# Attention kernel: the start value of the score banks comes from copies instead of matmuls, from the third cross pair on

## The chip, the cores and the metric

The kernel runs on one core of one Trainium2 chip. Its time is the device time of one execution in microseconds; lower is better.

## The reference, cut to what matters

```python
def _attention(x, cond, wq, wk, wv, wo, bo):
    q = (x @ wq).reshape(B, Sq, 16, 64)
    k = (cond @ wk).reshape(B, Sk, 16, 64)
    v = (cond @ wv).reshape(B, Sk, 16, 64)
    attn = softmax(einsum('bqhd,bkhd->bhqk', q, k) * 64 ** -0.5, axis=-1)
    out = einsum('bhqk,bkhd->bqhd', attn, v).reshape(B, Sq, 1024)
    return out @ wo + bo

h = _layernorm(x, g1, b1); x = _attention(h, h, wq1, wk1, wv1, wo1, bo1) + x
h = _layernorm(x, g2, b2); x = _attention(h, cond, wq2, wk2, wv2, wo2, bo2) + x
h = _layernorm(x, g3, b3)
a, gate = split(h @ w_ff1 + b_ff1, 2)
return a * gelu(gate) @ w_ff2 + b_ff2 + x
```

x is (8, 256, 128), the context (8, 1601, 96), all in float32.

## The kernel before, in words

The work is three stages in a row: self attention, cross attention, feed-forward. Each attention stage goes through 64 pairs: a pair is two heads of one of the 8 batches, 8 pairs to a batch, numbered g = 0 to 63 (hp is the pair's number in its batch). The change touches the cross stage alone.

In a cross pair the 1601 keys are 13 tiles of 128. Scores of a tile are one PSUM bank of 128 keys by 512 columns (two heads of 256 queries). Three banks serve in turn (NSB = 3; tile t of pair g is in bank (13 g + t) mod 3). The keys are held as differences: tile t holds its keys minus those of tile t - 3, so that a bank is never cleared inside a pair and the scores of tile t arise on top of those of tile t - 3. Only the first three tiles of a pair need a start value, and this is minus the maximum of each query, the same for all keys. So a score is followed by an exponential with no further subtraction.

The matmuls are in float32r with operands split into a high and a low part. A pair is 13 steps, and every engine has its own list, written out by hand and joined by semaphores. In step t

- TensorE does the scores of the tile three ahead (L1614, four matmuls of 256 columns; in front of tiles 0, 1 and 2 of a pair the seed on L1609, 512 columns, whose stationary operand `ones0` is a row of ones and whose moving operand is the row of minus the maximum), then one or two matmuls for the maxima of the pair two ahead (L1578, 400 columns into one of two banks), then other small work, and last the values of tile t (L1640, L1641, L1643, of 512 columns; L1630 and L1634 in step 12). Tiles 0, 1 and 2 of the next pair come in steps 10, 11 and 12.
- ScalarE does the exponential of the tile two ahead twice, p (L880) and p_hi (L881), and copies (L796): u_sb and q_hi in step 0, kap in steps 5 to 8, q_lo in step 10.
- VectorE does p_lo of the tile one ahead (L1172), reads each maxima bank by a reduction mxp (L1153), and in step 12 makes negm, minus the maximum (L1163). In step 0 it does q_lo (L1137), which needs ScalarE's q_hi. In the fourth pair of a batch it also copies the next context (L983).
- SyncE only issues transfers: the row of negm (L528) into a partition of `ct_hi`, the kap rows (L536), p_lo<-p_hi for the tail of the keys (L573), in the last pair of a batch the ends of the context (L506 to L508) and the d rows (L546), in the first one the context itself.

The row of negm goes out in four transfers of 128 values, each from one column of negm (128 partitions by 4) to one stretch of the row. TensorE waits for the row, the rest of q and the kap rows before tile 0 of the pair, and before each tile for the exponential that frees the bank:

```python
if t == 0:
    pe.wait_ge(s["mrow_in"][k], (pr.g // st.nq + 1) * 64)
    pe.wait_ge(s["qlo_done"], pr.g + 1)
pe.wait_ge(s["exp_done"], count(pr.g * st.nt + t - NSB + 1))
```

A maxima matmul waits until VectorE has read the bank two before it:

```python
pe.wait_ge(s["mx_read"], count(mx_count(st, pr) + n + 1 - len(mx)))
```

Of the kernel before, what the change touches and what calls it, by code (L numbers as in the profile page):

```python
# [40 lines left out]
P = 128  # L41
# [75 lines left out]
def build(nc, x, ctx, w, out):  # L117
# [15 lines left out]
    with ExitStack() as stack:  # L133
# [6 lines left out]
        def sem(name):  # L140
            return stack.enter_context(nc.semaphore(name))
# [56 lines left out]
        def flat(t):  # L198
# [7 lines left out]
        dk_hi = flat(raw[:, 1:3]).bitcast(F32R)  # L206
        dk_lo = flat(w1[:])

        CT_A = 11
        ct32 = wt.rearrange("p a c d -> p (a c d)")[0:DC, SKP:SKP + CT_A * P]  # L210
        ct32_end = sb("ct32_end", [DC, (CT - CT_A) * P])
# [32 lines left out]
            sem(n) for n in ("wr_ready", "wr_done", "wk_done", "diff_done", "d_ready", "dhi_done", "dlo_done",  # L244
                             "kap_ready", "kap_done", "qr_ready", "qr_done"))
        c32_done, c32_diff = sem("c32_done"), sem("c32_diff")
        kap_in = [sem(f"kap_in{n}") for n in range(2)]
        d_in = [sem(f"d_in{n}") for n in range(4)]
        end_in = sem("end_in")
# [260 lines left out]
        def mrows(sp, st):  # L510
            s = S[st.name]

            def row(pr):

                if st is SELF:
                    sp.wait_ge(s["mx_read"], mx_count(st, pr) + st.mx_groups)
                elif not (isinstance(pr.g, int) and pr.g == 0):
                    sp.wait_ge(s["negm_ready"], pr.g)
                q = pr.hp % st.nq
                for j in range(4):  # L520
                    if st is CROSS and isinstance(pr.g, int) and pr.g == 0:

                        sp.wait_ge(s["quarter_ready"], j + 1)
                    if st is SELF:
                        dst = q_hi[AUG:AUG + 1, q, j * P:(j + 1) * P]
                    else:
                        dst = ct_hi[AUG:AUG + 1, pr.bs % 2, m_row(pr)][:, j * P:(j + 1) * P]
                    sp.dma_start(dst.bitcast(F32), negm[:, q, j:j + 1].bitcast(F32)).then_inc(s["mrow_in"][q], 16)  # L528

            def kap_rows(pr, n, parts=range(4)):  # L530

                sp.wait_ge(kap_done, 4 * pr.g + 2 * n + 2)
                if pr.g > 0:
                    sp.wait_ge(s["scores_ready"], (pr.g - 1) * CT + (7, CT)[n])
                for i in parts:
                    sp.dma_start(x_stat[i][DC:P, KAP_IN[n]].bitcast(F32),  # L536
                                 kap[QROWS * i:QROWS * i + QROWS, KAP_IN[n]].bitcast(F32)).then_inc(kap_in[n], 16)

            def d_rows(b, n, parts=(x_old, x_new)):

# [7 lines left out]
            def body(pr, last):  # L548
# [7 lines left out]
                if st is CROSS:  # L556
                    after = pr.next(1, last)
                    new = pr.hp == NP_ - 1 and not last
                    if after and pr.g > 0:
                        row(after)  # L560
                    if new:
                        load_end(sp, pr.b + 1, (pr.bs + 1) % 2)
                        d_rows(pr.b + 1, 0)
                        d_rows(pr.b + 1, 1)
                    if after:
                        kap_rows(after, 0)
                    if after and pr.g == 0:
# [226 lines left out]
        def _(act):  # L794
# [20 lines left out]
            def d_high(n, b, bank):  # L815
# [3 lines left out]
                act.wait_ge(d_ready, b * 4 + n + 1)  # L819
                copy(dk_hi[0:DC, dcols(n)], bank[0:DC, 0:dwidth(n)]).then_inc(dhi_done, 1)  # L820

            def kap_copy(pr, n, bank):

                act.wait_ge(kap_ready, 4 * pr.g + n + 1)
                copy(kap[:, dcols(n)], bank[:, 0:dwidth(n)]).then_inc(kap_done, 1)
# [40 lines left out]
            def attention(st):  # L866
# [17 lines left out]
                def body(pr, last):  # L884
                    steps, nxt = plan(st, pr, last)
                    for t in range(st.nt):
# [2 lines left out]
                        ahead = tile_ahead(st, pr, t, LEAD_ACT, last)  # L889
                        if ahead:  # L890
                            exponentials(*ahead)
                        for what, arg in steps[t]:
                            if what == "z":
                                z_parts(st, pr.b + 1, (pr.bs + 1) % 2, z_bank[st])
# [76 lines left out]
        def _(dve):  # L971
            v = nc.vector

            def d_low(n, b, bank):

                dve.wait_ge(dhi_done, b * 4 + n + 1)
                v.tensor_tensor(out=dk_lo[0:DC, dcols(n)], in0=bank[0:DC, 0:dwidth(n)],
                                in1=dk_hi[0:DC, dcols(n)].bitcast(F32), op=ALU.subtract).then_inc(dlo_done, 1)

            def context_copy(n, b, bank):  # L980

# [158 lines left out]
            def maxima(st, pr, groups, mx=None):  # L1140
                s, k = S[st.name], pr.hp % st.nq
                mx = mx or mx_banks[st]
                for n in groups:
                    dve.wait_ge(s["mx_ready"], mx_count(st, pr) + n + 1)
                    if n == 0:

                        dve.wait_ge(s["mrow_in"][k], count(pr.g // st.nq * 64))
                    if st is SELF:
                        src = mx[n % len(mx)][:].rearrange("p (j k) -> p j k", j=QT)
                        v.tensor_reduce(negm[:, k, QT * n:QT * n + QT], src, AX.X, ALU.max,  # L1150
# [14 lines left out]
            def attention(st):  # L1165
# [9 lines left out]
                def body(pr, last):  # L1175
                    steps, nxt = plan(st, pr, last)
                    for t in range(st.nt):
                        ahead = tile_ahead(st, pr, t, LEAD_DVE, last)
                        if ahead:
                            low_part(*ahead)  # L1180
                        for what, arg in steps[t]:
# [139 lines left out]
        def _(pe):  # L1321
# [260 lines left out]
            def attention(st):  # L1582
                s = S[st.name]

                def scores(pr, t):
                    kp, k = pr.bs % 2, pr.hp % st.nq
                    if t == 0:

                        pe.wait_ge(s["mrow_in"][k], (pr.g // st.nq + 1) * 64)
# [13 lines left out]
                    if pr.hp == 0:  # L1603
                        for n in range(4):
                            if t == DGROUPS[n][0]:
                                pe.wait_ge(d_in[n], 16 * D_DMAS * (pr.b + 1))
                    if t < NSB:

                        mm(dst[:], ones0[:], ct_hi[:, kp, m_row(pr)], start=True, stop=False)  # L1609

                    for part, q in enumerate((q_hi, q_lo)):
                        for hh in range(PAIR):
                            h = slice(hh * SQ, hh * SQ + SQ)
                            ins = mm(dst[:, h], x_stat[2 * hh + part][:, c], q[:, k, h], start=False, stop=(part, hh) == (1, 1),  # L1614
                                     skip_group_check=t >= NSB)
                    ins.then_inc(s["scores_ready"], 1)

                def values(pr, t):
# [229 lines left out]
```

## Time and profile before

| | us |
|---|---|
| median of 3 runs | 1791.46 (1788.97 to 1793.9) |
| the profiled execution's own time | 1791.98 |
| its span | 1789.8 |
| TensorE busy | 1768.4 (99%) |
| VectorE busy | 1453.7 (81%) |
| ScalarE busy | 1448.2 (81%) |
| GpSimd busy | 441.0 (25%) |

The span is what the trace covers; the execution's own time has 2.2 us more around it. Matmuls are pipelined, so the time from the start of one to the start of the next is what one costs, and it is shorter than the duration that is listed for it. In the rows PE is TensorE, PEld its weight loads, DVE VectorE, ACT ScalarE, POOL GpSimd, SP SyncE.

### The profile page before, as it was taken

Reading aid. Unit: us, or ns where it says so; the run is one execution under the profiler, and the core shown is the slowest. Engines: PE = TensorE matmul, PEld = TensorE weight load, DVE = VectorE, ACT = ScalarE, POOL = GpSimd, SP = SyncE. Lnnn points to the kernel's source line nnn. Section 1 sums busy time; section 2 is a strip of 40 time slices with the busy share of each in tenths; the row PEclk is TensorE's granted clock in tenths of the full one; section 3 lists DMA queues with packets and bytes.
Section 4 is the critical chain, followed back from the end, with each engine's and each line's share of the span. In section 5 each row is a group of like instructions: output and inputs, shape, how many; then the busy total and the mean of one; then the engine's idle time right before and its main releaser. Section 6 shows DMA issues by size and latency. Waiting matters only on the chain.

```text
span 1789.8 us, 32265 instructions
## 1 busy us (share of the span) xinstructions
PE 1768.4 (99%) x10746; PEld 1532.0 (86%) x10746; DVE 1453.7 (81%) x2907; ACT 1448.2 (81%) x3164; POOL 441.0 (25%) x487
## 2 busy tenths in 40 slices
PE   8999999999999999999999999999999999999999
PEld 7888888878888888888888888888888888888877
DVE  6777777778888888888888888888888888888864
ACT  4778888868888887888888888888888888888883
POOL 1343333312230241024102421241223022301001
PEclk9999999999999999999999999999999999999999
DMA  5000010221123213212421141114111411131110
GB/s 131 1 2 2 9 34 2 39 52 40 39 70 86 45 40 86 66 41 47 100 52 40 39 112 40 39 42 120 40 40 43 116 40 40 40 98 39 40 39 24
DMA packets 137250, 90.16 MB, mean 50 GB/s; under 512 B 100160, under 2 KB 113344, under 8 KB 137088
## 3 DMA queue, kind: packets, MB, share of 16 engines
q1 hardware_dynamic: 136672, 87.98, 22.1%
q8 instruction: 88, 1.44, 0.3%
q14 instruction: 74, 0.61, 0.1%
q10 hardware_dynamic: 416, 0.13, 0.0%
HBM read 11.08 MB, written 1.05 MB: 7 GB/s over the span
## 4 chain that ended last, share of the span: by engine, by line
PE 92%; DMA 2%; SPq 2%; DVE 1%; ACT 1%; issue 1%; POOL 0%; ACTq 0%; DVEq 0%; POOLq 0%
PE bank L1614 21%; PE bank L1640 11%; PE bank L1643 11%; PE bank L1641 11%; PE bank L1578 10%; PE bank L1534 6%; PE bank L1609 3%; PE bank L1367 3%; PE bank L1574 2%; PE bank L1555 2%; PE bank L1557 2%; PE bank L1556 2%; PE bank L1595 2%; DMA x_new<-wt 2%; PE bank L1596 1%; PE bank L1597 1%
## 5 line engine op out<-in xcount | busy, mean ns | idle before, releaser
L1172 DVE TENSOR_TENSOR p_lo<-p,p_hi 128x512 fp32r<-128x512 f32 (+1 forms) x960 | 688.6, 718 | 11.1 <-ACT p_hi L881 10.3
L1153 DVE TENSOR_REDUCE mxp<-bank 128x1 f32<-128x400 f32 (+1 forms) x1024 | 560.6, 569 | 143.1 <-PE bank L1578 132.1
L880 ACT ACTIVATE p<-bank 128x512 f32<-128x512 f32 x960 | 587.9, 612 | 16.9 <-PE bank L1614 14.3
L881 ACT ACTIVATE p_hi<-bank 128x512 fp32r<-128x512 f32 x960 | 596.3, 621 | 0.0
L1578 PE MATMUL bank<-ct_hi,q_hi 96*128 96x400 f32 (+1 forms) x1024 | 320.0, 353 | 2.7 <-DVE mxp L1153 2.6
L745 POOL TENSOR_TENSOR o_sum<-o_sb,o_sum 128x256 f32<-128x256 f32 x112 | 89.3, 798 | 942.2 <-ACT o_sb L847 942.2
L1640 PE MATMUL bank<-p_hi,cn_hi 128*97 128x512 f32 x768 | 312.1, 406 | 0.4 <-ACT u_sb L796 0.4
L1643 PE MATMUL bank<-p_lo,cn_hi 128*97 128x512 f32 x768 | 302.8, 394 | 0.2 <-DVE p_lo L1172 0.2
L1641 PE MATMUL bank<-p_hi,cn_lo 128*97 128x512 f32 x768 | 301.7, 393 | 0.0
L1614 PE MATMUL bank<-q_lo,a_both 128*128 128x256 f32 x832 | 234.0, 281 | 0.0
L1614 PE MATMUL bank<-q_hi,x_new 128*128 128x256 f32 x832 | 233.8, 281 | 0.0
L1614 PE MATMUL bank<-q_hi,a_both 128*128 128x256 f32 x832 | 233.5, 281 | 0.0
L1614 PE MATMUL bank<-q_lo,x_new 128*128 128x256 f32 x832 | 233.4, 281 | 0.0
L1614 PEld LDWEIGHTS bank<-q_hi,a_both 128*128 128x128 f32 x832 | 156.8, 188 | 51.5
L1614 PEld LDWEIGHTS bank<-q_hi,x_new 128*128 128x128 f32 x832 | 157.0, 189 | 36.7
L1578 PEld LDWEIGHTS bank<-ct_hi,q_hi 96*128 96x128 f32 x1024 | 176.7, 189 | 7.4 <-DVE mxp L1153 5.3
L796 ACT ACTIVATE wt<-bank 128x512 fp32r<-128x512 f32 (+3 forms) x259 | 134.8, 520 | 55.5 <-PE bank L1367 45.9
L1643 PEld LDWEIGHTS bank<-p_lo,cn_hi 128*97 128x97 f32 x768 | 124.5, 162 | 53.7 <-DVE p_lo L1172 0.9
L847 ACT ACTIVATE o_sb<-bank,rden 128x128 f32<-128x128 f32 x512 | 145.8, 371 | 28.1 <-DVE rden L1094 22.6
L1614 PEld LDWEIGHTS bank<-q_lo,x_new 128*128 128x128 f32 x832 | 156.5, 188 | 0.0
L1614 PEld LDWEIGHTS bank<-q_lo,a_both 128*128 128x128 f32 x832 | 156.5, 188 | 0.0
L1137 DVE TENSOR_TENSOR q_lo<-bank,q_hi 128x512 fp32r<-128x512 f32 (+1 forms) x128 | 88.2, 689 | 83.9 <-ACT q_hi L796 83.7
(153 smaller groups left out, 2830.2 us busy)
## 6 DMA issues: line engine op xcount, KB each, us to landing
x_new<-wt SPq DMA_DIRECT2D x128, 112.0 KB, 2.2
a_both<-wt SPq DMA_DIRECT2D x128, 112.0 KB, 2.2
x_new<-wt SPq DMA_DIRECT2D x128, 96.0 KB, 2.1
a_both<-wt SPq DMA_DIRECT2D x128, 96.0 KB, 2.1
x_new<-raw SPq DMA_DIRECT2D x16, 384.0 KB, 5.2
a_both<-raw SPq DMA_DIRECT2D x16, 384.0 KB, 4.5
craw<-in_ctx SPq DMA_DIRECT2D x8, 576.0 KB
q_hi<-negm SPq DMA_DIRECT2D x256, 0.5 KB, 2.0
```

What stands on the lines that cost most here:

```text
L796: return nc.scalar.activation(dst, src, ACT.Copy)
L847: i = nc.scalar.activation(o_sb[:, hh, j, :], bank[:, j * (D + 2):j * (D + 2) + D], ACT.Copy, scale=rden[:, QT * hh + j:QT * hh + j + 1])
L880: nc.scalar.activation(p_32[0:kr, k, :], s_ps[bank][0:kr, :], ACT.Exp, scale=SCALE)
L881: nc.scalar.activation(p_hi[0:kr, k, :], s_ps[bank][0:kr, :], ACT.Exp, scale=SCALE).then_inc(s["exp_done"], 1)
L1153: v.tensor_reduce(mxp[:, k, n // 4, n % 4:n % 4 + 1], mx[n % len(mx)][:, 0:MXW[n % 4]], AX.X, ALU.max).then_inc(s["mx_read"], 1)
L1172: v.tensor_tensor(out=p_lo[0:kr, k, :], in0=p_32[0:kr, k, :], in1=p_hi[0:kr, k, :].bitcast(F32), op=ALU.subtract).then_inc(s["plo_done"], 1)
L1534: ins = mm(bank[:, j * (D + 2):(j + 1) * (D + 2)], u_sb[0:st.drows, hp % 2, c:c + P], bm[0:st.drows, h, :], start=True, stop=True)
L1578: ins = mm(mx[n % len(mx)][:, 0:xw], q_hi[0:DC, k, c:c + P], ct_hi[0:DC, kp, x0:x0 + xw], start=True, stop=True)
L1614: ins = mm(dst[:, h], x_stat[2 * hh + part][:, c], q[:, k, h], start=False, stop=(part, hh) == (1, 1), skip_group_check=t >= NSB)
L1640: mm(dst, vh, p_hi[0:kr, k, :], start=t == 0, stop=False)
L1641: mm(dst, vl, p_hi[0:kr, k, :], start=False, stop=False)
L1643: mm(dst, vh, p_lo[0:kr, k, :], start=False, stop=t == st.nt - 1).then_inc(s["pv_done"], 1)
```

## The change

From pair g = 2 on (PLAIN = 2) the seed matmul is left out. In its place:

- The row of negm goes out in one transfer of 128 partitions by 4 values, so that the row lies in the order (partition, quarter) and no longer (quarter, partition).
- Right behind it SyncE waits for the row and spreads it over 16 partitions of `mb[g % 2]`, then waits for that and spreads it from those over the other 112. The two `mb` tiles are the memory of zn_hi and zn_lo, which the self stage has done with. In the last pair of a batch the first two groups of d rows are issued between the two spreads.
- The spread row is copied into the three banks: banks of tiles 0 and 2 by VectorE at its steps 9 and 11, that of tile 1 by ScalarE at its step 9. The copy reads the row with a step of four values, which brings it back into the order of the queries. Each copy waits for the spread row and for the exponential that frees the bank, and TensorE waits for the copy (`seeded`) before the scores.

```diff
+        mb = [t.rearrange("p a q c -> p (a q c)").bitcast(F32) for t in (zn_hi, zn_lo)]
+        FAN = 8
+        def by_block(bank):
+            return bank[:].rearrange("p (j c) -> p j c", j=4)
+        def by_query(rows):
+            return rows.rearrange("p (c j) -> p j c", j=4)
+        def rows_in(st, pr):
+            if st is SELF:
+                return (pr.g // st.nq + 1) * 64
+            return (pr.g // st.nq + 1) * 16 + (48 if pr.g % st.nq < PLAIN else 0)
+        PLAIN = 2
+        SEED_BY = ('dve', 'act', 'dve')
+        SEED_STEP = {0: 9, 1: 10, 2: 11}
...
+                if st is CROSS and pr.g >= PLAIN:
+                    dst = ct_hi[AUG:AUG + 1, pr.bs % 2, m_row(pr)]
+                    sp.dma_start(dst.bitcast(F32), negm[:, q, :].bitcast(F32)).then_inc(s["mrow_in"][q], 16)
+                    return
...
+            def spread_row(pr):
+                sp.wait_ge(s["mrow_in"][pr.hp % st.nq], rows_in(st, pr))
+                dst, first = mb[pr.g % 2], P // FAN
+                src = ct_hi[AUG:AUG + 1, pr.bs % 2, m_row(pr)].bitcast(F32).rearrange("p (o c) -> p o c", o=1).to_broadcast([1, first, W])
+                sp.dma_start(dst[0:first], src).then_inc(mb_first[pr.g % 2], 16)
+            def spread_rest(pr):
+                dst, first = mb[pr.g % 2], P // FAN
+                sp.wait_ge(mb_first[pr.g % 2], 16 * (pr.g // 2))
+                src = dst[0:first].rearrange("p (o c) -> p o c", o=1).to_broadcast([first, FAN - 1, W])
+                sp.dma_start(dst[first:P], src).then_inc(mb_in[pr.g % 2], 16)
...
+                    spread = after and after.g >= PLAIN
                     if new:
                         load_end(sp, pr.b + 1, (pr.bs + 1) % 2)
+                    if spread:
+                        spread_row(after)
+                    if new:
                         d_rows(pr.b + 1, 0)
                         d_rows(pr.b + 1, 1)
+                    if spread:
+                        spread_rest(after)
                     if after:
                         kap_rows(after, 0)
...
+            def seed_scores(pr, t):
+                act.wait_ge(mb_in[pr.g % 2], 16 * (pr.g // 2))
+                act.wait_ge(S["cross"]["exp_done"], pr.g * CT + t - NSB + 1)
+                copy(by_block(s_ps[CROSS.bank(pr.g, t)]), by_query(mb[pr.g % 2])).then_inc(seeded[t], 1)
...
+                            n = t + LEAD_ACT + NSB - CT
+                            if n >= 0 and n < NSB and SEED_BY[n] == "act":
+                                seed_scores(after, n)
...
+                v.tensor_copy(by_block(s_ps[CROSS.bank(pr.g, t)]), by_query(mb[pr.g % 2])).then_inc(seeded[t], 1)
...
+                            for n in range(NSB):
+                                if t == SEED_STEP[n] and SEED_BY[n] == "dve":
+                                    seed_scores(after, n)
...
-                    if t < NSB:
-
+                    if t < NSB and pr.g < PLAIN:
                         mm(dst[:], ones0[:], ct_hi[:, kp, m_row(pr)], start=True, stop=False)
+                    if t < NSB and pr.g >= PLAIN:
+
+                        pe.wait_ge(seeded[t], pr.g - PLAIN + 1)
```

The waits of VectorE, SyncE and TensorE for the row count 16 for it instead of 64.

VectorE's list in steps 9 to 12 of a cross pair, before (p_lo is the low part of an exponential, mxp the reduction of a maxima bank):

```order
L1172 TENSOR_TENSOR p_lo<-p_32,p_hi 128x512 [waits cross_exp_done]
L1153 TENSOR_REDUCE mxp<-bank4 128x1 [waits cross_mx_ready]
L1153 TENSOR_REDUCE mxp<-bank5 128x1 [waits cross_mx_ready]
L1172 TENSOR_TENSOR p_lo<-p_32,p_hi 128x512 [waits cross_exp_done]
L1153 TENSOR_REDUCE mxp<-bank4 128x1 [waits cross_mx_ready]
L1172 TENSOR_TENSOR p_lo<-p_32,p_hi 65x512 [waits cross_exp_done]
L1153 TENSOR_REDUCE mxp<-bank5 128x1 [waits cross_mx_ready]
L1172 TENSOR_TENSOR p_lo<-p_32,p_hi 128x512 [waits cross_exp_done]
L1153 TENSOR_REDUCE mxp<-bank4 128x1 [waits cross_mx_ready]
L1153 TENSOR_REDUCE mxp<-bank5 128x1 [waits cross_mx_ready]
```

and the same place now:

```order
L1043 COPY bank0<-zn_lo 128x512 [waits cross_exp_done,mb_in1]
L1237 TENSOR_TENSOR p_lo<-p_32,p_hi 128x512 [waits cross_exp_done]
L1218 TENSOR_REDUCE mxp<-bank4 128x1 [waits cross_mx_ready]
L1218 TENSOR_REDUCE mxp<-bank5 128x1 [waits cross_mx_ready]
L1237 TENSOR_TENSOR p_lo<-p_32,p_hi 128x512 [waits cross_exp_done]
L1218 TENSOR_REDUCE mxp<-bank4 128x1 [waits cross_mx_ready]
L1043 COPY bank2<-zn_lo 128x512 [waits cross_exp_done,mb_in1]
L1237 TENSOR_TENSOR p_lo<-p_32,p_hi 65x512 [waits cross_exp_done]
L1218 TENSOR_REDUCE mxp<-bank5 128x1 [waits cross_mx_ready]
L1237 TENSOR_TENSOR p_lo<-p_32,p_hi 128x512 [waits cross_exp_done]
L1218 TENSOR_REDUCE mxp<-bank4 128x1 [waits cross_mx_ready]
L1218 TENSOR_REDUCE mxp<-bank5 128x1 [waits cross_mx_ready]
```

Two copies into the score banks have come in, one ahead of p_lo of tile 10 and one ahead of p_lo of tile 12; nothing else has changed its place.

SyncE's queue in the last pair of a batch, before (ct_hi<-negm is the row, cn_end and cn_hi the ends of the context, raw the d rows, wt the kap rows):

```order
L528 DMA ct_hi<-negm 1x128x1 [waits cross_negm_ready]
L528 DMA ct_hi<-negm 1x128x1 x3
L506 DMA cn_end<-cn_hi 65x98 [waits cross_vlo_done]
L507 DMA cn_end<-cn_lo 2x98
L508 DMA cn_hi<-cn_lo 63x98
L546 DMA a_both<-raw 96x2x384 [waits cross_scores_ready,dhi_done]
L546 DMA x_new<-raw 96x2x384
L546 DMA a_both<-raw 96x2x512 [waits cross_scores_ready,dhi_done]
L546 DMA x_new<-raw 96x2x512
L536 DMA a_both<-wt 32x896 [waits cross_scores_ready,kap_done]
L536 DMA a_both<-wt 32x896
L536 DMA x_new<-wt 32x896 x2
```

and now (zn_hi is the tile of the spread row):

```order
L546 DMA ct_hi<-negm 1x128x4 [waits cross_negm_ready]
L530 DMA cn_end<-cn_hi 65x98 [waits cross_vlo_done]
L531 DMA cn_end<-cn_lo 2x98
L532 DMA cn_hi<-cn_lo 63x98
L572 DMA zn_hi<-ct_hi 16x1x512 [waits cross_mrow_in0]
L588 DMA a_both<-raw 96x2x384 [waits cross_scores_ready,dhi_done]
L588 DMA x_new<-raw 96x2x384
L588 DMA a_both<-raw 96x2x512 [waits cross_scores_ready,dhi_done]
L588 DMA x_new<-raw 96x2x512
L579 DMA zn_hi<-zn_hi 112x1x512 [waits mb_first0]
L564 DMA a_both<-wt 32x896 [waits cross_scores_ready,kap_done]
L564 DMA a_both<-wt 32x896
```

Three issues of the row have gone; the first spread stands between the ends of the context and the d rows, the second between the d rows and the kap rows. In the other pairs the two stand right behind the row.

## Rows read from the trace of the kernel before

**Rows 1.** The page, part 1: busy time of each engine over the span.
```profile
PE 1768.4 (99%) x10746; PEld 1532.0 (86%) x10746; DVE 1453.7 (81%) x2907; ACT 1448.2 (81%) x3164; POOL 441.0 (25%) x487
```

**Rows 2.** Table by stretch; columns: us, then each engine's busy time (instructions), clock, DMA.
```profile
610.40:1710.80 1100.40, 1093.79 (x6618) 947.46 (x6616) 932.87 (x1806) 921.78 (x1969) 254.56 (x255) 1.00 0.25 58
935.90:957.10 21.20, 21.20 (x130) 18.47 (x129) 18.61 (x36) 17.76 (x39) 8.23 (x8) 1.00 0.20 42
957.10:979.70 22.60, 22.60 (x143) 19.69 (x142) 19.53 (x39) 19.64 (x43) 3.50 (x4) 1.00 0.18 39
```

**Rows 3.** Waits of TensorE between 600 and 1720 us: total, times, longest.
```profile
PE bank L1609 <- DMA x_new<-wt: 6.0, 8, 1.3
```

**Rows 4.** Timeline of TensorE, steps 10 to 12 of one cross pair: start, duration.
```profile
951.61 0.40 PE L1609 MATMUL bank<-ct_hi,ones 97*128 97x512 f32 x1
951.85 0.29 PE L1614 MATMUL bank<-q_hi,a_both 128*128 128x256 f32 x1
...
953.32 0.40 PE L1609 MATMUL bank<-ct_hi,ones 97*128 97x512 f32 x1
953.56 0.29 PE L1614 MATMUL bank<-q_hi,a_both 128*128 128x256 f32 x1
...
954.91 0.39 PE L1609 MATMUL bank<-ct_hi,ones 97*128 97x512 f32 x1
955.14 0.28 PE L1614 MATMUL bank<-q_hi,a_both 128*128 128x256 f32 x1
...
955.61 0.53 PE L1578 MATMUL bank<-ct_hi,q_hi 96*128 96x400 f32 x2
...
956.44 0.28 PE L1614 MATMUL bank<-q_hi,a_both 128*128 128x256 f32 x1
```

**Rows 5.** Groups by line, shapes kept apart: VectorE's copies out of a bank.
```profile
L983 DVE COPY wt<-bank 96x512 f32<-96x512 f32 x14 | 9.6, 687 | 5.5 <-ACT ct_hi L796 4.7
...
L983 DVE COPY ct_end<-bank 96x256 f32<-96x256 f32 x7 | 2.9, 421 | 0.4
```

**Rows 6.** Timeline of VectorE, the same steps and the start of the next pair.
```profile
949.95 0.68 DVE L1172 TENSOR_TENSOR p_lo<-p,p_hi 128x512 fp32r<-128x512 f32 x1
950.93 1.06 DVE L1153 TENSOR_REDUCE mxp<-bank 128x1 f32<-128x400 f32 x2 [0.30 <-PE bank L1578]
...
954.42 0.57 DVE L1153 TENSOR_REDUCE mxp<-bank 128x1 f32<-128x400 f32 x1 [0.55 <-PE bank L1578]
954.91 0.68 DVE L1172 TENSOR_TENSOR p_lo<-p,p_hi 128x512 fp32r<-128x512 f32 x1
956.00 1.05 DVE L1153 TENSOR_REDUCE mxp<-bank 128x1 f32<-128x400 f32 x2 [0.40 <-PE bank L1578]
...
958.73 0.69 DVE L1137 TENSOR_TENSOR q_lo<-bank,q_hi 96x512 fp32r<-96x512 f32 x1 [0.88 <-ACT q_hi L796]
```

**Rows 7.** Groups by line: ScalarE's copy of a whole bank.
```profile
L796 ACT ACTIVATE wt<-bank 128x512 fp32r<-128x512 f32 x128 | 76.6, 598 | 19.4 <-PE bank L1367 17.9
```

**Rows 8.** Timeline of ScalarE in the same steps.
```profile
950.33 0.60 ACT L881 ACTIVATE p_hi<-bank 128x512 fp32r<-128x512 f32 x1
...
952.82 0.76 ACT L796 ACTIVATE q_lo<-bank 32x256 fp32r<-32x256 f32 x2 [0.91 <-PE bank L1379]
```

**Rows 9.** Timeline of the DMA queue of SyncE in that pair.
```profile
936.10 2.98 SPq L528 DMA_DIRECT2D ct_hi<-negm  x4
947.12 1.20 SPq L536 DMA_DIRECT2D a_both<-wt  x2
...
951.94 0.60 SPq L573 DMA_DIRECT2D p_lo<-p_hi  x1
```

**Rows 10.** DMA issues: count, size of each, median us from issue to landing.
```profile
x_new<-raw SPq DMA_DIRECT2D x16, 384.0 KB, 5.2
...
ct_hi<-negm SPq DMA_DIRECT2D x256, 0.5 KB, 2.0
x_new<-raw SPq DMA_DIRECT2D x8, 288.0 KB, 3.7
```

More of the change, by code:

```diff
@@ L246, in build @@
         c32_done, c32_diff = sem("c32_done"), sem("c32_diff")
+        seeded = [sem(f"seeded{t}") for t in range(NSB)]
+        mb_in = [sem(f"mb_in{k}") for k in range(2)]
+        mb_first = [sem(f"mb_first{k}") for k in range(2)]
         kap_in = [sem(f"kap_in{n}") for n in range(2)]
@@ L891, in body @@
                             exponentials(*ahead)
+                        after = pr.next(1, last)
+                        if st is CROSS and after and after.g >= PLAIN:
+                            n = t + LEAD_ACT + NSB - CT
+                            if n >= 0 and n < NSB and SEED_BY[n] == "act":
+                                seed_scores(after, n)
                         for what, arg in steps[t]:
@@ L978, in d_low, with seed_scores @@
                                 in1=dk_hi[0:DC, dcols(n)].bitcast(F32), op=ALU.subtract).then_inc(dlo_done, 1)
+            def seed_scores(pr, t):
+                dve.wait_ge(mb_in[pr.g % 2], 16 * (pr.g // 2))
+                dve.wait_ge(S["cross"]["exp_done"], pr.g * CT + t - NSB + 1)
+                v.tensor_copy(by_block(s_ps[CROSS.bank(pr.g, t)]), by_query(mb[pr.g % 2])).then_inc(seeded[t], 1)
             def context_copy(n, b, bank):
@@ L1145, in maxima @@
                     if n == 0:
-                        dve.wait_ge(s["mrow_in"][k], count(pr.g // st.nq * 64))
+                        dve.wait_ge(s["mrow_in"][k], count(pr.g // st.nq * 64) if st is SELF or pr.g < st.nq else rows_in(st, pr) - 16)
                     if st is SELF:
@@ L1178, in body @@
                         ahead = tile_ahead(st, pr, t, LEAD_DVE, last)
+                        after = pr.next(1, last)
+                        if st is CROSS and after and after.g >= PLAIN:
+                            for n in range(NSB):
+                                if t == SEED_STEP[n] and SEED_BY[n] == "dve":
+                                    seed_scores(after, n)
                         if ahead:
@@ L1587, in scores @@
                     if t == 0:
-                        pe.wait_ge(s["mrow_in"][k], (pr.g // st.nq + 1) * 64)
+                        pe.wait_ge(s["mrow_in"][k], rows_in(st, pr))
                         pe.wait_ge(s["qlo_done"], pr.g + 1)
@@ L1614, in scores @@
                             ins = mm(dst[:, h], x_stat[2 * hh + part][:, c], q[:, k, h], start=False, stop=(part, hh) == (1, 1),
-                                     skip_group_check=t >= NSB)
+                                     skip_group_check=t >= NSB or pr.g >= PLAIN)
                     ins.then_inc(s["scores_ready"], 1)
```

## The prediction

> **What bounds the kernel now.** I read the page's busy times first. TensorE is busy 1768.4 of 1789.8 us, VectorE and ScalarE 81% each [rows 1]. An average over both stages decides nothing, so the next view is the table by stretch: between the maxima rows that end two distant cross pairs, 51 pairs take 1100.40 us, 21.58 each; TensorE is busy for 1093.79 of them, VectorE for 932.87, ScalarE for 921.78, at a granted clock of 1.00 all along [rows 2]. So a cross pair ends when TensorE is through its list. The reader should see that TensorE has 0.13 us of idle time a pair, VectorE 3.3 us. The undisturbed pair of 21.20 us that ends at 957.10 [rows 2] is the one I walk through below. The waits view adds that what idle time TensorE has before the seeds belongs to the kap transfers (6.0 us in 8 waits) [rows 3].
>
> **What is removed.** 62 of 64 cross pairs lose three seed matmuls on L1609. Their listed durations (0.40) overlap the next matmul and are no price; the price is the distance to the start of the next: 951.61 to 951.85, 953.32 to 953.56, 954.91 to 955.14, that is 0.24 + 0.24 + 0.23 = 0.71 us [rows 4]. 62 x 0.71 = 44.0 us, all on the path, since TensorE has no gap there. The seed's weight load runs beside the matmul ahead and is worth nothing more. Between kap fill and kap wait no seed stands, so a kap wait neither grows nor shrinks.
>
> **What VectorE gets.** Two copies of 128x512 a pair. The trace has no copy into a bank. Nearest row: the copy 96x512 out of one, 0.687 us; 96x256 takes 0.421, so a column costs 1.04 ns [rows 5]. Behind another instruction such a one takes up about 0.61 us (p_lo starts at 949.95, the next could at 950.56). Lower bound 0.42 (as for half the columns, if SBUF were read two at a time), upper bound 1.22, every column at double price (0.687 + 512 x 1.04 ns). The reason for an upper bound so far up: the copy reads every fourth float of the spread row, a 16-byte step, and no row of this trace shows such a read. I take 0.69, as both nearest rows move one column per step whatever their operands are.
> The Trainium skill, "Advanced Engine Details and Errata", SBUF Cachelines, says that SBUF is read in lines of 16 bytes and that an access pattern that takes a new line with each access pays a penalty. By it the copy lies above 0.69 and the sum loses some or all of its gain; no run here shows it yet, and it is the first rival.
>
> **The walk with 0.69.** VectorE [rows 6] is done with step 8's maximum at about 949.95. Seed 0 then runs to 950.6; TensorE wants it at 951.61: 1.0 spare. p_lo of tile 10 follows at 950.56, the two maxima of step 9 at 951.16 and 951.65, p_lo 11 at 952.13, the maximum of step 10 at 952.73, seed 2 at 953.22 to 953.9, p_lo 12 at 953.83, the maximum of step 11 from 954.43 to 955.00.
> TensorE: step 10's scores start at 951.61 instead of 951.85; from there to the next seed it takes 1.47 and loses nothing, so step 11 starts at 953.08, step 12 1.35 later, at 954.43 (seed 2 is there since 953.9), and the next pair 1.30 later, at 955.73 instead of 956.44 [rows 4]. In step 12 two maxima start 0.47 and 0.66 into the step, the second at 955.09, and it needs the bank that VectorE has read out by 955.00. That is 0.1 to spare: the narrowest place. From there VectorE is behind until q_lo, before which it idled 0.88 us for ScalarE's q_hi [rows 6]; there it is level again. So its 1.2 us more a pair fit into gaps it has.
>
> **What ScalarE gets.** One copy, 0.60 as its 128x512 [rows 7], some 0.5 in a row, behind the exponential of tile 11 (950.33 to 950.93). It had 0.91 us idle before q_lo at 952.82, so q_lo and what follows stay in time, but the exponential of tile 12 ends near 952.45 instead of 951.91 [rows 8]. Behind it on SyncE's queue waits the tail transfer p_lo<-p_hi, issued at 951.94 for 0.60 [rows 9], landing some 2.0 later (the landing of the small ones) [rows 10], 954.5; TensorE's last values matmul of the pair takes it at about 956.2, one matmul ahead of 956.44 [rows 4]. With the change: there at 955.1, wanted at 955.5. 0.4 is left of 1.7.
>
> **SyncE's queue.** The row of the maximum is one issue instead of four (they took 2.98 us from 936.10) [rows 9]. Then SyncE waits for its landing, spreads it to 16 partitions, waits again, spreads to 112. 0.6 + 2.0, twice, and a third time with 224 KB, for which I allow 0.6 + 3.7 (the landing of 288 KB) [rows 10]: 9.5 us, done by 945.6. Queued behind are the kap transfers, which started at 947.12 [rows 9], and the seed that needs the row starts at 949.95. So 1.5 and 4.3 us spare: nothing on the path. In a batch's last pair the second spread is queued behind 1.3 MB of d rows, each landing 5.2 us after its issue [rows 10]; three fewer row issues (1.8 us) pay for it. Seven such pairs.
>
> **Sum.** -44.0. For the two narrow places (0.1 and 0.4 us), for the batch's fourth pair, where VectorE also copies the context in steps 9 and 11 and is busy 19.53 of 22.60 [rows 2], and for the d-row pairs I take 0.1 us a pair, 6 us; bounds 0 and 0.3 a pair, 19 us. The profiled execution took 1791.98 (span 1789.8), so 1754.0; the median of the runs shown is 0.5 lower: **1753.5**. Own range 1745 to 1767.
>
> **Rivals.**
> *A, the strided read costs double (slower).* Seeds of 1.22, taking up 1.14. Place: steps 9 to 12 of VectorE. Seed 0 to 951.2, still in time. But the maxima of step 9 start at 951.7, the first bank is free at 952.3 where TensorE wants it at 952.09: +0.25. Seed 2 ends at 954.95, TensorE wants it at 954.7: +0.3. Then the bank for step 12's second maximum is read out at 956.0, wanted at 955.66: +0.4. The next pair starts at 956.7 instead of 956.44: +0.26 a pair, +16 us, **1808**. It turns where the seed takes about 1.1. For it: the 16-byte steps, which no row shows at full speed. Against: VectorE's rows all keep near one column per 1.04 ns. Chance 0.18. The page of the Trainium skill named above would have it so.
> *B, it costs half more.* 0.95 a seed; only the second maximum of step 12 waits, some 0.4: gain 0.3 a pair, **1773**. Chance 0.12.
> *C, the row comes late.* If a spread DMA reading one partition takes longer than any of its size here, TensorE waits at step 10. Only the seven d-row pairs are near enough; 1 us in each is 7 us more: **1761**. Against: 4.3 us spare elsewhere. Chance 0.06.
> *D, the seeds were hidden, or the gain becomes waits.* TensorE would wait at step 10 for what it did the seed beside. The spacing of 0.24 with no gap ahead [rows 4] speaks against. **1791**, chance 0.04.
>
> **The numbers.** Mine has 0.60. 0.3% (5.4 us) is about what a measurement of this kernel can tell from no change. Faster: 0.60 + 0.12 + 0.06 = 0.78; same 0.04; slower 0.18. Leaving A and D out gives 0.78 of the cases; B with some 10 us about it sets the upper end: 1745 to 1784.
>
> **What would show it.** Right: 6 seed matmuls left on L1609's successor; a cross pair near 21.0 (51 of them 31 us shorter); VectorE's copies near 0.69 and ScalarE's near 0.6; no TensorE wait on a seed; VectorE above 90% of a pair. Wrong if the copies last over 1 us (A), if scores of tile 0 wait on a copy that waits on a zn transfer (C), or if the waits view shows the maxima matmuls behind VectorE's reductions for over 19 us.

## The result, and the profile after

The changed kernel takes **1800.77 us** (median of 5 runs, 1800.73 to 1803.16), the kernel before 1791.46: a ratio of 1.0057 [1.0042, 1.0072]. It is slower by half a per cent; the forecast was 1753.5, in a range from 1745 to 1784. The profiled execution took 1803.16, span 1801.1. One execution of one kernel further down (a step of two floats and 300 columns added) took 2405.31 us at a granted clock of 0.65 and is left out of that kernel's ratio.

Part 1 of the page after, busy time of each engine:

```profile
PE 1770.5 (98%) x10560; PEld 1498.5 (83%) x10560; DVE 1553.0 (86%) x3031; ACT 1515.3 (84%) x3226; POOL 434.9 (24%) x487
```

TensorE has 186 matmuls fewer (3 x 62: the seeds are gone) and is nonetheless busy for as long as before [rows 1]. Its busy time takes in short waits: the listed duration of a matmul reaches over the start of the next (the matmul of 939.30 further down, with 0.40, covers the wait behind it), and a matmul that waits for its bank is listed longer (the 0.88 further down). VectorE has 99 us more. The groups by line after, shapes kept apart, say where from; this is the first view to read:

```profile
L1043 DVE COPY bank<-zn_lo 128x512 f32<-128x512 f32 x62 | 66.0, 1065 | 0.8 <-ACT p_hi L935 0.8
...
L844 ACT ACTIVATE bank<-zn_lo 128x512 f32<-128x512 f32 x31 | 34.1, 1100 | 2.8
```

A copy takes 1.07 us on VectorE and 1.10 on ScalarE, where 0.69 and 0.60 were forecast from [rows 5, 7]: VectorE has 132 us of them, where 124 x 0.69 would be 86. (Their ends overlap their neighbours, so its busy time grows by less.)

The table by stretch after, with the same 51 pairs as in [rows 2], then an undisturbed pair and a batch's fourth (columns: us, then busy time (instructions) of PE, PEld, DVE, ACT, POOL, clock, DMA share, GB/s):

```profile
617.13:1722.01 1104.88, 1091.03 (x6464) 915.91 (x6462) 1014.62 (x1908) 977.44 (x2021) 249.15 (x255) 1.00 0.35 70
920.93:942.22 21.29, 21.19 (x127) 17.83 (x126) 19.59 (x41) 18.88 (x41) 1.08 (x1) 1.00 0.29 55
963.50:986.95 23.45, 23.01 (x143) 19.44 (x142) 21.24 (x42) 20.93 (x44) 3.50 (x4) 1.00 0.27 50
```

51 pairs take 4.5 us more than before [rows 2], the undisturbed pair 0.09 more, the fourth 0.85 more. The granted clock is 1.00 in all three. Of the 11.3 us between the two spans, 5.0 lie ahead of the second cross pair, in a stretch that the change hardly touches (its maxima row begins at 381.44 before and 386.44 after; in the ten other executions profiled here it begins between 381.2 and 386.0): a spread between executions. The 62 pairs behind it are 6.2 us longer.

The timeline of VectorE in the pair that ends at 942.22, from step 8 on (start, duration, what ended the idle time ahead of it):

```profile
934.38 0.57 DVE L1218 TENSOR_REDUCE mxp<-bank 128x1 f32<-128x400 f32 x1 [0.42 <-PE bank L1648]
934.87 1.07 DVE L1043 COPY bank<-zn_hi 128x512 f32<-128x512 f32 x1
935.86 0.68 DVE L1237 TENSOR_TENSOR p_lo<-p,p_hi 128x512 fp32r<-128x512 f32 x1
...
938.50 1.05 DVE L1043 COPY bank<-zn_hi 128x512 f32<-128x512 f32 x1
939.47 0.67 DVE L1237 TENSOR_TENSOR p_lo<-p,p_hi 65x512 fp32r<-65x512 f32 x1
940.07 0.56 DVE L1218 TENSOR_REDUCE mxp<-bank 128x1 f32<-128x400 f32 x1
940.55 0.67 DVE L1237 TENSOR_TENSOR p_lo<-p,p_hi 128x512 fp32r<-128x512 f32 x1
941.15 1.04 DVE L1218 TENSOR_REDUCE mxp<-bank 128x1 f32<-128x400 f32 x2
```

From 934.38 to 942.2 VectorE has no gap (nor in the rows left out), where before it waited for a maximum in almost every step [rows 6]. A copy occupies it for 0.98 us (934.87 to 935.86, 938.50 to 939.47). TensorE in the same steps:

```profile
936.54 0.28 PE L1686 MATMUL bank<-q_hi,a_both 128*128 128x256 f32 x1
...
939.30 0.40 PE L1715 MATMUL bank<-p_lo,cn_hi 128*97 128x512 f32 x1
939.70 0.35 PE L1686 MATMUL bank<-q_hi,a_both 128*128 128x256 f32 x1
...
940.25 0.88 PE L1648 MATMUL bank<-ct_hi,q_hi 96*128 96x400 f32 x2
...
941.43 0.28 PE L1686 MATMUL bank<-q_hi,a_both 128*128 128x256 f32 x1
```

Step 12's scores could start 0.23 behind the matmul of 939.30, at 939.53; they start at 939.70, behind VectorE's second seed, which runs to 939.55. The two maxima matmuls of step 12, listed with 0.53 before, take 0.88: they wait for banks that VectorE has not read out. From step 10's scores to the next pair's it is 4.89 us, against 4.83 from the first seed matmul on before [rows 4]. The waits between 600 and 1720 us say the same (total, times, longest):

```profile
PEld bank L1648 <- DVE mxp L1218: 24.1, 71, 0.5
...
PE bank L1686 <- DMA x_new<-wt: 3.5, 6, 1.0
PE bank L1686 <- DVE bank L1043: 2.7, 8, 0.5
```

TensorE's new wait is for VectorE's maxima, at 24.1 us above the 19 that the forecast named as a sign of its failure; copies of over 1 us were another. The kap transfers cost no more than before [rows 3].

### The profile page after: what moved, and what is told of

It is laid out like the page before. It is cut to its first block, busy times and chain, and to the rows that moved or that the text cites. A ratio compares the mean times of both kernels' runs of the same rounds, so it can differ in the third digit from the quotient of the medians.

```text
span 1801.1 us, 32382 instructions
## 1 busy us (share of the span) xinstructions
PE 1770.5 (98%) x10560; PEld 1498.5 (83%) x10560; DVE 1553.0 (86%) x3031; ACT 1515.3 (84%) x3226; POOL 434.9 (24%) x487
## 3 DMA queue, kind: packets, MB, share of 16 engines
HBM read 11.08 MB, written 1.05 MB: 7 GB/s over the span
## 4 chain that ended last, share of the span: by engine, by line
PE 70%; DVE 23%; issue 3%; SPq 2%; ACT 2%; DMA 1%; DVEq 0%; ACTq 0%
PE bank L1686 14%; DVE mxp L1218 8%; PE bank L1648 8%; PE bank L1712 8%; PE bank L1715 8%; PE bank L1713 8%; DVE p_lo L1237 7%; DVE bank L1043 7%; PE bank L1604 6%; PE bank L1437 2%; PE bank L1627 2%; PE bank L1625 2%; PE bank L1644 2%; PE bank L1626 2%; PE bank L1665 2%
## 5 line engine op out<-in xcount | busy, mean ns | idle before, releaser
L934 ACT ACTIVATE p<-bank 128x512 f32<-128x512 f32 x960 | 586.2, 611 | 14.1 <-PE bank L1686 11.3
L1648 PE MATMUL bank<-ct_hi,q_hi 96*128 96x400 f32 (+1 forms) x1024 | 340.6, 364 | 10.5 <-DVE mxp L1218 5.1
L1686 PE MATMUL bank<-q_hi,a_both 128*128 128x256 f32 x832 | 238.9, 287 | 8.6 <-DMA x_new<-wt 3.9
L1648 PEld LDWEIGHTS bank<-ct_hi,q_hi 96*128 96x128 f32 x1024 | 180.6, 188 | 38.9 <-DVE mxp L1218 33.8
```

Of the source, the lines that this page charges most:

```text
L934: nc.scalar.activation(p_32[0:kr, k, :], s_ps[bank][0:kr, :], ACT.Exp, scale=SCALE)
L1648: ins = mm(mx[n % len(mx)][:, 0:xw], q_hi[0:DC, k, c:c + P], ct_hi[0:DC, kp, x0:x0 + xw], start=True, stop=True)
```

## The experiments

Theory T1: VectorE's time in the copies is the whole matter. The 16-byte step makes them dear, and what VectorE gets beyond its slack is handed on to TensorE. Rivals: ScalarE's dear copy delays the tail of p_lo; the transfers of the spread delay something; or the walk itself is wrong, and TensorE would wait with cheap copies too.

The texts put down ahead of the first runs use letters of their own: theory S is that the 16-byte step makes the copies dear, rival W that any copy from SBUF into a bank takes 1.07 us, rival D that the time is lost in the transfers (not the D of the prediction).

All periods in this section are distances between the starts of two negm rows on VectorE; "last pair" is the last of a batch.

**Step of one float, and four row transfers.** The row goes out in the order j, then c, so that the copies read contiguously (the waits for the row count 64 again):

```diff
-            return rows.rearrange("p (c j) -> p j c", j=4)
+            return rows.rearrange("p (j c) -> p j c", j=4)
...
-                    dst = ct_hi[AUG:AUG + 1, pr.bs % 2, m_row(pr)]
-                    sp.dma_start(dst.bitcast(F32), negm[:, q, :].bitcast(F32)).then_inc(s["mrow_in"][q], 16)
+                    for j in range(4):
+                        dst = ct_hi[AUG:AUG + 1, pr.bs % 2, m_row(pr)][:, j * P:(j + 1) * P]
+                        sp.dma_start(dst.bitcast(F32), negm[:, q, j:j + 1].bitcast(F32)).then_inc(s["mrow_in"][q], 16)
```

> The row goes out in four transfers again, so that it lies in the order of the queries, and the copies read it column by column; all else as in the changed kernel. If the 16-byte step doubles a column (theory S), VectorE's copy into a bank falls from 1.07 to 0.60 to 0.70 us, ScalarE's from 1.10 to about 0.65, and the kernel comes to 1750 to 1762. If any copy from SBUF into a bank costs that much (rival W), the copies stay at 1.07 and the time at 1795 to 1803. If the time is lost in the two spreading transfers (rival D), the copies may fall but the time stays above 1785.

**Seeds by matmul, the spreads kept.** The run above with `SEED_BY = ('pe', 'pe', 'pe')` and TensorE's seed matmul and group check as before the change: the transfers alone.

> All seeds are matmuls again, no engine copies into a bank, but the two spreading transfers stay on SyncE's queue behind the row of four transfers. Theory S: nothing of the loss is there, so 1789 to 1795, as before the change. Rival D: the transfers or the waits on SyncE's queue cost 10 us or more, 1800 and above.

**A reduction ahead of each of VectorE's copies.** The first run with 300 columns of extra work on VectorE, into a tile that nobody reads:

```diff
+                dve.wait_ge(pad_done, 2 * (pr.g - PLAIN) + t // 2)
+                v.tensor_reduce(pad[:, 0:1], mb[pr.g % 2][:, 0:300], AX.X, ALU.max).then_inc(pad_done, 1)
                 v.tensor_copy(by_block(s_ps[CROSS.bank(pr.g, t)]), by_query(mb[pr.g % 2])).then_inc(seeded[t], 1)
```

> As the kernel with copies column by column, but ahead of each of VectorE's copies stands a reduction of 300 columns of the spread row into a spare tile, which takes up some 0.38 us, what the step adds to a copy. Nothing else is strided. If what matters is how long VectorE is held in steps 9 to 12 (the walk of rival A), most of the gain over the changed kernel is gone: 1780 to 1800. If the slow copies hurt in another way (the bank or SBUF held against TensorE), this runs like the kernel without the pad, 1750 to 1765.

**Step of two floats, and two row transfers.** The order is a, then c, then k, with j = 2a + k:

```diff
-            return bank[:].rearrange("p (j c) -> p j c", j=4)
+            return bank[:].rearrange("p (a k c) -> p a k c", a=2, k=2)
...
-            return rows.rearrange("p (c j) -> p j c", j=4)
+            return rows.rearrange("p (a c k) -> p a k c", a=2, k=2)
...
+                    for a in range(2):
+                        dst = ct_hi[AUG:AUG + 1, pr.bs % 2, m_row(pr)][:, 2 * a * P:2 * (a + 1) * P]
+                        sp.dma_start(dst.bitcast(F32), negm[:, q, 2 * a:2 * a + 2].bitcast(F32)).then_inc(s["mrow_in"][q], 16)
```

> The row goes out in two transfers of 128 partitions by 2 values, and the copies read it with a step of two values, 8 bytes. If what costs is a new 16-byte line with each value (theory S in the form of lines), a step of 8 bytes has two values in a line and the copies are as fast as without a step, 0.60 to 0.70, and the time 1750 to 1762. If any step costs (S in the form of 'not adjacent'), the copies stay near 1.07 and the time near 1800. Rival W: 1.07 and 1800 too, but then the kernel without a step shows the same.

What the four measured. First the copies, in the groups of the run with a step of one:

```profile
L1044 DVE COPY bank<-zn_lo 128x512 f32<-128x512 f32 x62 | 42.4, 684 | 0.8 <-ACT p_hi L936 0.8
...
L845 ACT ACTIVATE bank<-zn_lo 128x512 f32<-128x512 f32 x31 | 18.7, 604 | 2.8
```

and with a step of two:

```profile
L1044 DVE COPY bank<-zn_lo 128x512 f32<-128x512 f32 x62 | 42.4, 684 | 0.8 <-ACT p_hi L936 0.8
...
L845 ACT ACTIVATE bank<-zn_hi 128x512 f32<-128x512 f32 x31 | 19.8, 640 | 2.8
```

Same data, same tile, same bank: 0.684 us with a step of 4 bytes and of 8, 1.067 with 16. The step of 16 bytes is what costs, 0.383 us a copy on VectorE and 0.50 on ScalarE; a step of 8 costs nothing on VectorE and 0.04 on ScalarE. So rival W is out.

| kernel | median, us | ratio to before | undisturbed pair | 4th | 5th | 6th | 7th | seven last pairs |
|---|---|---|---|---|---|---|---|---|
| before | 1791.46 | 1 | 21.20 | 22.62 | 21.18 | 21.38 | 21.27 | 151.3 |
| changed | 1800.77 | 1.0057 [1.0042, 1.0072] | 21.28 | 23.44 | 20.90 | 21.53 | 21.84 | 149.5 |
| step 1, 4 rows | 1780.05 | 0.9944 [0.9925, 0.9963] | 20.51 | 22.66 | 20.15 | 21.11 | 21.10 | 162.5 |
| step 2, 2 rows | 1762.43 | 0.9843 [0.9826, 0.9859] | 20.52 | 22.68 | 20.16 | 21.11 | 21.11 | 148.0 |
| spreads, seeds by matmul | 1810.86 | 1.0107 [1.0086, 1.0128] | 21.21 | 22.61 | 21.19 | 21.40 | 21.27 | 166.0 |
| step 1 + 300 columns | 1816.88 | 1.0145 [1.0126, 1.0164] | 21.26 | 23.41 | 20.90 | 21.51 | 21.85 | 165.4 |

(Periods in us, medians over the batches of one profiled execution; the last column is a sum.)

With copies of 0.684 the undisturbed pair falls by 0.69 us, as the walk had it, so the walk is not what failed. The 300 columns put it back to the changed kernel's figure, and the fourth to seventh pairs too. The version with a step of two beats both kernels.

The copies came out as theory S had them, the times of three of the four runs did not: 1780.05 where 1750 to 1762 was expected, 1810.86 where 1789 to 1795 was (and 1800 or more was to speak for the transfers), 1816.88 where 1780 to 1800 was. The fourth, 1762.43, missed 1750 to 1762 by 0.4.

What was missing is in the last column. Three of these kernels are dear in the seven last pairs, among them the one without any seed copy. The queue of SyncE in such a pair with four row transfers (the run with a step of one):

```profile
1037.98 2.99 SPq L547 DMA_DIRECT2D ct_hi<-negm  x4
...
1052.11 1.22 SPq L565 DMA_DIRECT2D x_new<-wt  x2
```

and with two (the run with a step of two):

```profile
1029.66 1.22 SPq L547 DMA_DIRECT2D ct_hi<-negm  x2
...
1042.21 1.22 SPq L565 DMA_DIRECT2D x_new<-wt  x2
```

The row takes 1.77 us less of the queue with two, and the last kap issue ends 13.77 us behind its start (1043.43) instead of 15.35 (1053.33). TensorE, in the first and in the second:

```profile
1055.59 0.46 PE L1687 MATMUL bank<-q_hi,a_both 128*128 128x256 f32 x1 [2.10 <-DMA x_new<-wt]
```

```profile
1045.68 0.36 PE L1687 MATMUL bank<-q_hi,a_both 128*128 128x256 f32 x1 [0.51 <-DMA x_new<-wt]
```

The wait is 1.59 us shorter where the issue ends 1.58 earlier. In this pair it costs more than its own length. The table by stretch of the run with a step of one, up to the end of that wait and behind it:

```profile
1037.78:1055.59 17.81, 15.71 (x96) 13.32 (x94) 13.80 (x27) 14.97 (x32) 2.02 (x2) 1.00 0.58 133
1055.59:1058.50 2.91, 2.91 (x10) 2.41 (x11) 2.24 (x5) 1.20 (x3) 0.00 (x0) 0.52 0.93 282
```

TensorE stood still for 2.10 us, and for the next 2.91 the granted clock is 0.52, its level of 1.2 GHz. A values matmul then follows the next after 0.43 us instead of 0.23. 2.91 x 0.48 = 1.4 us: with the 1.59 it makes 3.0 of the 3.1 by which this pair (24.20) is longer than the other kernel's (21.07). Behind the wait of 0.51 the clock stays at 1.00.

Not every wait of that length does this. The same kernel has one of 2.51 us that ends at 886.19, and behind it the clock stays up:

```profile
886.19:889.10 2.91, 2.91 (x18) 2.49 (x19) 2.69 (x6) 1.82 (x5) 0.00 (x0) 1.00 0.93 279
```

That pair takes 23.01. In all the kernels profiled here TensorE has 25 waits of 1.76 to 2.56 us between 500 and 1720 us; 12 of them, from 1.76 to 2.56, were followed by the lower clock and 13, from 1.76 to 2.56 too, were not, and none of the shorter ones was. What decides between them is open.

**Without the spreads in the last pair.** The kernel with seeds by matmul, `spread = after and after.g >= PLAIN and not new`, and SyncE's count of the first spreads adapted to it.

> All seeds are matmuls and the spreads are issued, as in the run that kept only the spreads, but not in the last pair of a batch, where the d rows are issued. Nothing reads the spread rows, so what they hold does not matter. If the 20 us of that run arose only there (kap rows late behind the spread and four row transfers), this is back at 1789 to 1795. If the spreads cost in every pair, it stays above 1800.

1792.26 us, 1.0013 [1.0002, 1.0024], as expected if the loss arises in the last pairs alone; these sum to 150.7, with the four row transfers still there. TensorE's waits on the kap rows between 600 and 1720 us are these, ahead of and after taking the spreads out of seven pairs:

```profile
PE bank L1679 <- DMA x_new<-wt: 14.3, 10, 2.3
```

```profile
PE bank L1679 <- DMA x_new<-wt: 3.3, 7, 0.6
```

So it takes both, four row transfers and a spread, to make the kap rows late: four transfers without the spread fit, and so does the spread behind one or two. The other 55 spreads are hidden: the pairs that have them take what they took before (an undisturbed one 21.20), and this kernel is at the time of before within 0.25%.

**The second spread earlier in the last pair.** The kernel with a step of two, with `spread_rest(after)` between the two groups of d rows instead of behind both.

> The kernel with a step of two values; in the last pair of a batch the second spread is issued behind the first group of d rows instead of the second. If the wait for the kap rows there comes from the bytes and issues ahead of them, the order of these two changes little or costs SyncE a wait on the first spread: 1760 to 1768. If it was the spread that came late, up to 4 us are won: 1757 to 1760.

1782.55, 0.9956 [0.9937, 0.9974]: 20 us worse than where it started, against the expectation. Of the 16.8 us between the two profiled executions (1779.46 and 1762.65), 16.6 lie in the seven last pairs (164.6 against 148.0). In one of them:

```profile
1035.50 1.21 SPq L547 DMA_DIRECT2D ct_hi<-negm  x2
...
1048.63 1.22 SPq L565 DMA_DIRECT2D x_new<-wt  x2
```

```profile
1053.15 0.36 PE L1688 MATMUL bank<-q_hi,a_both 128*128 128x256 f32 x1 [2.16 <-DMA x_new<-wt]
```

Here the kap issues end 14.35 us behind the row's start, 0.58 later than with the old order, and the matmul starts 3.30 behind their end instead of 2.25: 1.05 us more to land. Both together are 1.63 of the 1.65 by which the wait grew. The seed that this was meant to hasten was not the one that TensorE waited for.

**How the loss grows with VectorE's time.** The kernel with a step of two, with 150 and with 300 columns of reduction ahead of VectorE's copies:

> The kernel with a step of two values, with a reduction of 150 columns ahead of each of VectorE's copies, about 0.22 us each, 27 us of VectorE's time in all. By the walk (place of VectorE in steps 9 to 12) the first 0.1 us a pair is free and the rest is handed on to TensorE: 20 to 28 us above the kernel without it, 1780 to 1790. If VectorE still had its idle time to spare (a mean of 1 us a pair), it would cost under 8 us, 1762 to 1770.

> The kernel with a step of two values, with a reduction of 300 columns ahead of each of VectorE's copies, about 0.38 us each: as much as the step of four values adds to a copy there. ScalarE's copy stays short and the row is two transfers. If VectorE's time in the copies is the whole loss of the changed kernel, a plain cross pair takes 21.2 to 21.3 us, as there, and the kernel comes to 1797 to 1803. If ScalarE's copy of 1.10 us had a share, this is faster than the changed kernel by over 5 us.

The groups of the second, the reduction and ScalarE's copies (VectorE's take 0.684 as before):

```profile
L1046 DVE TENSOR_REDUCE pad<-zn_lo 128x1 f32<-128x300 f32 x62 | 28.2, 454 | 0.9 <-ACT p_hi L937 0.8
...
L846 ACT ACTIVATE bank<-zn_lo 128x512 f32<-128x512 f32 x31 | 19.8, 639 | 2.8
```

A reduction occupies VectorE for 0.37 us (931.26 to 931.63) with 300 columns, 0.22 with 150; together with the copy of 0.59 the former is the 0.96 to 0.98 of the changed kernel's copy. The times are 1784.34, 0.9969 [0.9959, 0.9979], and 1801.58, 1.0055 [1.0039, 1.0072]. The latter is the changed kernel's ratio, and its pairs are 21.25, 23.40, 20.89, 21.49 and 21.85, the changed kernel's row of the table to 0.04 us, although ScalarE's copies take 0.639 and not 1.10. Only its last pairs are 3.0 us longer in all. VectorE's copies are the whole loss in the pairs; ScalarE's dear copy has no share that shows. Both times are as expected.

The undisturbed pair is 20.52 with nothing added, 20.95 with 0.44 us in all, 21.25 with 0.74. Here every microsecond beyond 0.59 a copy is handed on in full. In the sixth pair and the last of a batch less is: of the 0.77 that the changed kernel's two copies take more, 0.42 and 0.21 arrive (in the last pair the row is also one transfer instead of two).

**ScalarE takes the first seed too.** The kernel with a step of two; in the fourth, sixth and seventh pair of a batch ScalarE does the seed of tile 0:

```diff
+        def seed_by(pr):
+
+            return ('act', 'act', 'dve') if pr.hp in (3, 5, 6) else SEED_BY
```

Both engines' lists now ask `seed_by(pr)`.

> The kernel with a step of two values; in the fourth, sixth and seventh pair of a batch, which gained 0 to 0.3 us instead of 0.7, ScalarE copies into the bank of tile 0 as well, one step earlier, and VectorE only into that of tile 2. If VectorE's list holds these pairs, each gets 0.3 to 0.6 us back, 7 to 13 us in all: 1749 to 1757. If something else holds them (the kap chain, GpSimd), 1760 to 1765; if ScalarE's list has no place for it, above 1766.

1765.61, 0.9869 [0.9854, 0.9885]: no gain, a miss. The seventh pair fell by 0.3 (20.82), the sixth rose by 0.10 (21.21) and the fourth by 0.26 (22.94). In the fourth ScalarE is as full as VectorE; with a step of two, and the seed still VectorE's, that pair reads:

```profile
944.38:967.07 22.69, 22.60 (x143) 19.41 (x143) 20.47 (x42) 20.54 (x45) 3.50 (x4) 1.00 0.29 54
```

VectorE is busy for 20.47 us of it and ScalarE for 20.54. The seventh alone:

> The kernel with a step of two values, with ScalarE copying into the bank of tile 0 as well in the seventh pair of a batch alone, the one pair of three that gained by it (20.8 instead of 21.1 us). 8 such pairs by 0.3: 2 us below the kernel with a step of two values, 1759 to 1762. Above 1764 the gain was chance.

1761.47, 0.9832 [0.9816, 0.9848]. The seventh pair is 20.95, 0.16 less, but the kernel, though inside the range expected, can't be told from the one with a step of two.

**What the kernel with a step of two still loses.** The prediction allowed for 6 us of losses; 44.0 - 28.5 = 15.5 were lost. By the table an undisturbed pair gained 0.68 of 0.71, the fourth nothing, the fifth 1.02, the sixth 0.27, the seventh 0.16, the last 0.47. VectorE in the last steps of a fourth pair:

```profile
959.67 0.68 DVE L1044 COPY bank<-zn_hi 128x512 f32<-128x512 f32 x1
...
961.83 0.54 DVE L1049 COPY wt<-bank 96x384 f32<-96x384 f32 x1
...
965.06 0.40 DVE L1049 COPY ct_end<-bank 96x256 f32<-96x256 f32 x1
```

The context copies of L1049 and the seeds stand in one row without a gap, in the rows left out too; the extra time of the fourth pair comes back in part in the fifth. In a sixth pair VectorE's other work is longer:

```profile
998.48 1.06 DVE L1238 TENSOR_TENSOR p_lo<-p,p_hi 128x512 fp32r<-128x512 f32 x1
999.46 0.56 DVE L1219 TENSOR_REDUCE mxp<-bank 128x1 f32<-128x402 f32 x1
999.95 1.04 DVE L1238 TENSOR_TENSOR p_lo<-p,p_hi 128x512 fp32r<-128x512 f32 x1
...
1001.99 1.02 DVE L1238 TENSOR_TENSOR p_lo<-p,p_hi 128x512 fp32r<-128x512 f32 x1
```

while GpSimd is at work from 998.16 to 1002.47:

```profile
998.16 3.72 POOL L730 TENSOR_TENSOR raw<-wt,zeros 96x384 fp32r<-96x384 f32 x3
1001.86 0.61 POOL L730 TENSOR_TENSOR raw<-ct_end,zeros 96x256 fp32r<-96x256 f32 x1
```

Three p_lo cost 0.36 us more each. The kernel before has the same three long ones (1.06, 1.04 and 1.04 in its sixth pair from 1000.90 on), and there the slack took most of it (the pair is 0.18 longer than an undisturbed one). A seventh pair has three longer ones, of 1.35, 1.17 and 1.30 us, beside another operation of GpSimd; the first of them:

```profile
1017.34 1.35 DVE L1238 TENSOR_TENSOR p_lo<-p,p_hi 128x512 fp32r<-128x512 f32 x1
```

```profile
1017.12 1.01 POOL L737 TENSOR_TENSOR w<-wt,raw 96x384 fp32r<-96x384 f32 x1 [0.93 <-PE bank L1438]
```

That these are what the sixth and the seventh pair lost is argued from the timeline, not shown: GpSimd's work was not moved. In the seventh it fits that taking a seed off VectorE won back 0.3 and 0.16.

## Why the prediction was wrong

**The step that failed is the price of VectorE's copy** ("What VectorE gets"). It took 0.69 from rows of a contiguous copy, on the ground that both nearest rows move one column per step whatever their operands are. That holds for a step of 4 and of 8 bytes (0.684 both). For this read it is 1.067, 0.75 ns a column more, inside the bounds of 0.42 to 1.22 but 55% above the value taken. The text named the 16-byte step as a thing that no row showed at full speed, and still gave most of its chance to full speed. Of the 47.3 us between forecast and measurement 38.3 lie between the changed kernel and the one with a step of two. The Trainium skill, "Advanced Engine Details and Errata", SBUF Cachelines, says that at least two hits on a line of 16 bytes are needed to keep full speed, and here the measurement agrees: with 8 bytes each line of 16 is hit twice and the copy costs what the contiguous one does, with 16 bytes each access opens a new line, and it does not.

**What is removed**: right. 44.0 us was its price: an undisturbed pair loses 0.69 of 0.71 where VectorE is in time.

**The walk**: right in its mechanism and its narrow place (step 12's second maximum). It put the point from which the pair gets longer than before at a copy of 1.1 us. Measured, 20.52 + 2 x (d - 0.684) reaches 21.20 at d = 1.02 (20.52 to 21.28 for 0.383 a copy gives nearly that slope). The difference is mostly the 0.1 us that the walk kept to spare ahead of that maximum, by spending VectorE's gaps one by one. No such spare is there: in the timeline after, the work of steps 9 to 12 is one row that ends with the pair, and all beyond 0.68 is handed on.

**Rival A** is the mechanism that came: the read with a new line at each access, TensorE behind the maxima, 24.1 us of such waits. Its price was a doubling, 1.22, which was the prediction's own bound; at 1.07, between its 1.22 and B's 0.95, its place and its sign held, and 1800.77 lies between their 1808 and 1773. It had 0.18 of the chance, and the range ended at 1784, short of it. B's price was too low: 150 columns more, which make a copy of some 0.90, already took 1784.34, where B had 1773 for 0.95.

**What ScalarE gets**: 0.60 forecast, 1.10 measured, the same failure; its cover held, since the run with the dear time on VectorE alone gives the same pairs.

**SyncE's queue and rival C**: in the changed kernel nothing comes later than before, as forecast. The margin in the last pairs is thin, though. Three issues more eat it, and what TensorE then waits for is not the row but the kap transfers queued behind the spread (14.3 us in 10 waits, in the run with a step of one). VectorE does wait there for the spread row, 9.0 us in 6 waits, but the run without any seed copy has the same 14.3 on TensorE.

**The 6 us for narrow places** was mis-sized even with the cheap copy: 15.5, or 0.25 a pair, inside its bounds of 0 to 0.3. Most lie in the fourth, sixth and seventh pairs.

**Rival D** is excluded: the kernel with cheap copies gains 28.5 us.

## What to carry to other kernels

Before work is moved to an engine that is 85% busy, write down the byte step of every operand: an fp32 access pattern that takes one value out of each 16 bytes has its own price (here 0.383 us on 512 columns), and a reordering in the transfer ahead of it, here two issues instead of one, buys it back. Where the receiving engine has one unbroken row of work up to the end of the period, charge every excess in full instead of spending its gaps one by one. And look at the granted clock behind a TensorE stall of about 2 us: where it falls, which it did here behind 12 of 25, the stall costs more than its length.

## What was not expected of the hardware

- 16 bytes is dear, 8 is free: 0.684, 0.684 and 1.067 us on VectorE for steps of 4, 8 and 16 bytes; 0.604, 0.64 and 1.10 on ScalarE. Only these three were measured, with fp32 and 512 columns.
- A wait of 2.10 us of TensorE was followed by 2.91 us at 0.52 of the clock, one of 2.51 us in the same kernel by none. Length alone doesn't tell them apart: 12 of 25 waits of 1.76 to 2.56 us had the lower clock behind them, and no shorter one.
- The same p_lo of 128x512 takes 0.68 us by itself, 1.02 to 1.06 beside GpSimd's `raw<-wt,zeros` (L730) and 1.16 to 1.36 beside its `w<-wt,raw` (L737). The Trainium skill, "SBUF — State Buffer", "Who interferes with whom", has a VectorE instruction with two inputs in SBUF contend with a GpSimd instruction that reads SBUF, for a port pair that they share. The timeline agrees for these two: p_lo has two such inputs, while the maxima between them, read from a bank, keep their 0.56. It doesn't for all: beside GpSimd's 128x192 operations that make cn_hi and cn_lo, which have two inputs as well, p_lo takes 0.67 to 0.76. No run here takes GpSimd's work away.
- A transfer of two floats a partition (1.0 KB) takes 0.61 us of SyncE's queue, one of a single float 0.75 in the same pair of a batch, one of all four 0.52. So the row in two transfers costs 0.7 us of the queue more than in one.
